# Expert weights copied per chunk and expert from one array into a ring of four buffers

**Trace summary.** How to read it: one execution, slowest core, us unless ns; L and a number is a source line. 1 busy time by engine, 2 the same in 40 slices (tenths; PEclk the granted TensorE clock), 3 DMA queues, 4 the chain that set the end, 5 groups by cost and what they waited for, 6 DMA issues and landing times.

```text
span 413.7 us, 14640 instructions
## 1 busy us (share of the span) xinstructions
PE 367.2 (89%) x5454; PEld 267.5 (65%) x5454; DVE 302.9 (73%) x748; ACT 278.8 (67%) x647; POOL 136.0 (33%) x327
## 2 busy tenths in 40 slices
PE   4857999999999876998889968899999999999995
PEld 1435766676666655766666656688667777777773
DVE  2976788888888757666676775566796777777775
ACT  2475776776767456777767774576867777777773
POOL 8034236344363243655656443850200000000000
PEclk9998799999999999999999998699999999999999
DMA  7145122212222232553343320500024031130300
GB/s 214 40 105 111 40 60 57 61 38 57 58 57 57 40 42 44 75 78 67 67 76 58 76 41 1 135 21 1 21 63 113 2 96 60 36 95 0 95 19 19
DMA packets 58982, 24.77 MB, mean 60 GB/s; under 512 B 53299, under 2 KB 57801, under 8 KB 58182
## 3 DMA queue, kind: packets, MB, share of 16 engines
q1 hardware_dynamic: 58586, 24.19, 26.5%
q0 software_dynamic: 96, 0.07, 0.2%
q10 hardware_dynamic: 268, 0.08, 0.1%
HBM read 10.06 MB, written 1.68 MB: 28 GB/s over the span
## 4 chain that ended last, share of the span: by engine, by line
PE 67%; DVE 16%; ACT 8%; issue 5%; DMA 2%; ACTq 0%; POOL 0%; DVEq 0%
PE score_banks L1829 5%; PE score_banks L1826 5%; PE score_banks L1827 5%; PE image_banks L1235 5%; PE image_banks L662 5%; PE score_banks L721 4%; PE score_banks L1815 3%; PE score_banks L1817 3%; PE score_banks L1816 3%; DVE negmax L852 3%; PE bank L739 2%; PE bank L1280 2%; PE bank L756 2%; PE score_banks L688 2%; ACT vals L1334 2%
## 5 line engine op out<-in xcount | busy, mean ns | idle before, releaser
L1978 DVE TENSOR_TENSOR hidden_lo<-hidden,hidden_hi 128x512 fp32r<-128x512 f32 x96 | 65.6, 685 | 22.5 <-ACT hidden_hi L1882 22.4
L1880 ACT ACTIVATE hidden<-score_banks 128x512 f32<-128x512 f32 x64 | 38.3, 599 | 23.8 <-PE score_banks L1817 18.5
L1829 PE MATMUL score_banks<-hidden_lo,w_hi 128*96 128x512 f32 x96 | 39.1, 407 | 2.0 <-DVE hidden_lo L1978 2.0
L1826 PE MATMUL score_banks<-hidden_hi,w_hi 128*96 128x512 f32 x96 | 39.1, 408 | 0.6 <-ACT hidden_hi L1882 0.6
L956 POOL TENSOR_TENSOR stack<-qk,ones 128x192 f16<-128x192 f32 x32 | 16.4, 512 | 70.8 <-DVE qk L893 69.9
L1827 PE MATMUL score_banks<-hidden_hi,w_lo 128*96 128x512 f32 x96 | 38.5, 401 | 0.0
L1882 ACT ACTIVATE hidden_hi<-score_banks 128x512 fp32r<-128x512 f32 x64 | 38.0, 593 | 0.0
L852 DVE TENSOR_REDUCE negmax<-score_banks 128x12 bf16<-128x768 f32 x32 | 30.4, 951 | 2.3 <-PE score_banks L688 1.5
L808 ACT ACTIVATE probsT<-score_banks 128x384 f32<-128x384 f32 x32 | 15.7, 490 | 24.0 <-PE score_banks L721 24.0
L1880 ACT ACTIVATE hidden<-bank 128x512 f32<-128x512 f32 x32 | 19.1, 598 | 17.7 <-PE bank L1817 16.1
L721 PE MATMUL score_banks<-perm,probs 128*128 128x128 f32 x192 | 29.3, 291 | 0.0
(11 more groups left out here) (214 smaller groups left out, 965.4 us busy)
## 6 DMA issues: line engine op xcount, KB each, us to landing
xT_all<-gate_scratch SPq DMA_DIRECT2D x8, 768.0 KB, 5.2
x_all<-in_x SPq DMA_DIRECT2D x4, 384.0 KB, 7.9
out<-moe_final SPq DMA_DIRECT2D x8, 192.0 KB, 2.0
qkT<-stack SPq DMA_TRANSPOSE x64, 2.7
w<-in_w SPq DMA_DIRECT2D x1, 579.0 KB
w<-in_w SPq DMA_DIRECT2D x1, 576.0 KB, 6.5
w_qkv<-in_w_qkv SPq DMA_DIRECT2D x2, 144.0 KB, 6.7
perm<-in_permutations SPq DMA_DIRECT2D x1, 256.0 KB, 2.8
```

Source lines behind the costliest of these rows:

```text
L1826: pe.matmul(y, w2_hi[:, m, :], hidden_hi[m % HBUF][:], start=(i == 0), stop=False)
L1829: last = pe.matmul(y, w2_hi[:, m, :], hidden_lo[m % HBUF][:], start=False, stop=(i == HC - 1))
L1880: nc.scalar.activation(hidden[m % 2][:], h_bank[m % HBUF], ACT.Gelu)
L1978: v.tensor_tensor(hidden_lo[m % HBUF][:], hidden[m % 2][:], hidden_hi[m % HBUF][:], ALU.subtract).then_inc(q["hidden_lo"], 1)
```

**Timings so far.**

| what | value |
|---|---|
| median of three runs | 419.25 us |
| the profiled execution | 415.46 us, its span 413.7 us |
| PE busy over the span | 367.2 us (89%) |
| DVE, ACT, POOL busy | 302.9, 278.8, 136.0 us |
| PE busy, 290 to 390 us of the span | 98.11 of 100 us |
| DMA share, 290 to 390 us | 0.22 |
| chain that ended last | PE 67%, DVE 16%, ACT 8% |

**Reference program.**

```python
scores = jnp.einsum('bsd,de->bse', x, gate_w) + gate_b
probs = jax.nn.softmax(scores, axis=-1)
topk_vals, topk_idx = jax.lax.top_k(probs, TOP_K)
mask = jnp.sum(jax.nn.one_hot(topk_idx, NUM_EXPERTS, dtype=probs.dtype), axis=-2)
masked = probs * mask
masked = masked / (jnp.sum(masked, axis=-1, keepdims=True) + 1e-09)
h = jax.nn.gelu(jnp.einsum('bsd,edh->ebsh', x, w1) + b1[:, None, None, :], approximate=False)
y = jnp.einsum('ebsh,ehd->ebsd', h, w2) + b2[:, None, None, :]
out = jnp.einsum('bse,ebsd->bsd', masked, y)
```

**Change tried.** The four split weight arrays become one array, with one block of 1344 floats on each of 128 partitions for each expert (high and low of the first matrix, high and low of the second). PE no longer reads it: for every pair of chunk and expert SP reads the expert's number from a table in SBUF and copies that block, 688 KB, into one of four buffers (`w_now`), 32 copies in all. The copy for expert e of chunk c+1 waits until expert e of chunk c has been used, and stands in SP's program among the stores and the gate loads. GpSimd clears the rows that the first matrix doesn't fill. The first attention layer's buffers are released before the expert stage's are laid out.

```diff
+BLOCK = 2 * HID + 2 * HC * C
+LOW1, HIGH2, LOW2 = HID, 2 * HID, 2 * HID + HC * C
+WRING = 4
...
-        w1_hi, w1_lo = (sb("w1_" + n, [K1, EXPERTS * HID], F32R) for n in ("hi", "lo"))
-        w2_hi, w2_lo = (sb("w2_" + n, [P, NH, C], F32R) for n in ("hi", "lo"))
+        w_split = sb("w_split", [P, EXPERTS, BLOCK], F32R)
+        visits = sb("visits", [1, CHUNKS * EXPERTS], I32)
...
+        nc.gpsimd.memset(s["w_split"][C:P, :, 0:2 * HID].bitcast(F32), 0.0).then_inc(s["block_zeroed"], 1)
+        pool.wait_ge(s["block_zeroed"], 1)
...
             for n in range(N):
                 a1["sp_stacks"](sp, n, n // 2, n % 2)
+            moe["first_weights"](sp)
             moe["sync"](sp)
...
     def pe_first(pe, c, m):
 
-        w = slice(m * P, (m + 1) * P)
-        pe.matmul(h_bank[m % HBUF], w1_hi[:, w], xT_hi[:, c, :], start=True, stop=False)
-        pe.matmul(h_bank[m % HBUF], w1_hi[:, w], xT_lo[:, c, :], start=False, stop=False)
-        pe.matmul(h_bank[m % HBUF], w1_lo[:, w], xT_hi[:, c, :], start=False, stop=True).then_inc(q["hidden_ps"], 1)
+        e, i = divmod(m, HC)
+        if i == 0:
+            at_least(pe, w_loaded[e], 16 * (c + 1))
+        high, low = (w_now[e][0:K1, at + i * P:at + (i + 1) * P] for at in (0, LOW1))
+        pe.matmul(h_bank[m % HBUF], high, xT_hi[:, c, :], start=True, stop=False)
+        pe.matmul(h_bank[m % HBUF], high, xT_lo[:, c, :], start=False, stop=False)
+        pe.matmul(h_bank[m % HBUF], low, xT_hi[:, c, :], start=False, stop=True).then_inc(q["hidden_ps"], 1)
...
+    def load_weights(sp, c, e):
+
+        at_least(sp, q["hidden_used"], NH * (c - 1) + HC * (e + 1))
+        expert = sp.value_load(visits[0:1, bass.ds(EXPERTS * c + e, 1)], min_val=0, max_val=EXPERTS - 1)
+        sp.dma_start(w_now[e][:].bitcast(F32),
+                     w_split[:].bitcast(F32)[:, bass.ds(expert, 1), :].rearrange("p e x -> p (e x)")).then_inc(
+                         w_loaded[e], 16)
+
+    def first_weights(sp):
+
+        sp.wait_ge(s["visits_loaded"], 16)
+        sp.wait_ge(s["w_split_done1"], 1 + MIDDLE)
+        sp.wait_ge(s["w_split_done2"], 1 + MIDDLE)
+        for e in range(EXPERTS):
+            load_weights(sp, 0, e)
+
     def sync_program(sp):
         store_gates(sp, 0)
         load_spread(sp, 0, 0)
         load_spread(sp, 1, 1)
+        load_weights(sp, 1, 0)
+        load_weights(sp, 1, 1)
+        load_weights(sp, 1, 2)
+        load_weights(sp, 1, 3)
         store_output(sp, 0, 0)
         store_gates(sp, 1)
         load_spread(sp, 2, 0)
+        for e in range(EXPERTS):
+            load_weights(sp, 2, e)
         store_output(sp, 1, 1)
         load_spread(sp, 3, 1)
         with sp.Fori(1, CHUNKS // 2 - 1) as cc:
             for k in range(2):
-                store_output(sp, 2 * cc + k, k)
-                load_spread(sp, 2 * cc + k + 2, k)
+                c = 2 * cc + k
+                for e in range(EXPERTS):
+                    load_weights(sp, c + 1, e)
+                    if e == 1:
+                        store_output(sp, c, k)
+                        load_spread(sp, c + 2, k)
+        for e in range(EXPERTS):
+            load_weights(sp, CHUNKS - 1, e)
         store_output(sp, CHUNKS - 2, 0)
         store_output(sp, CHUNKS - 1, 1)
```

More of the change, by code:

```diff
@@ L24 @@
 F32R = mybir.dt.float32r
+I32 = mybir.dt.int32
 ALU = mybir.AluOpType
@@ L87, in build @@
         b2_cols = w1[0:C, EXPERTS * HID + EXPERTS:]
-        w1_hi, w1_lo = (sb("w1_" + n, [K1, EXPERTS * HID], F32R) for n in ("hi", "lo"))
-        w2_hi, w2_lo = (sb("w2_" + n, [P, NH, C], F32R) for n in ("hi", "lo"))
+        w_split = sb("w_split", [P, EXPERTS, BLOCK], F32R)
+        visits = sb("visits", [1, CHUNKS * EXPERTS], I32)
+        visits_loaded, block_zeroed = sem("visits_loaded"), sem("block_zeroed")
         moe_hi, moe_lo = (sb("moe_" + n, [K1, CHUNKS, CHUNK], F32R) for n in ("hi", "lo"))
@@ L126, in build, with sb_early @@
         tables_set, bias_split = sem("tables_set"), sem("bias_split")
-        buffers = [attention_buffers(sb, layer) for layer in range(2)]
+        second_buffers = attention_buffers(sb, 1)
+        buffers = [None, second_buffers]
         s = locals()
-        setup = loads_and_tables(nc, sb, sem, a, s)
-        layers = [window_attention(nc, sb, sem, s), row_attention(nc, sb, sem, s)]
+        second = row_attention(nc, sb, sem, s)
+        with ExitStack() as early:
+            def sb_early(name, shape, dt=F32):
+                return early.enter_context(nc.sbuf_tensor(name, shape, dt))
+            buffers[0] = attention_buffers(sb_early, 0)
+            setup = loads_and_tables(nc, sb_early, sem, a, s)
+            layers = [window_attention(nc, sb_early, sem, s), second]
+        s["w_split_done1"], s["w_split_done2"] = layers[0]["q"]["w1_split"], layers[0]["q"]["w2_split"]
         whole_program(nc, s, setup, layers, experts(nc, sb, sem, s, out))
@@ L318, in sync_experts @@
         sp.dma_start(s["earlier"][:], a["earlier"].partition_broadcast(P)).then_inc(s["experts_loaded"], 16)
+        sp.dma_start(s["visits"][:], a["visits"]).then_inc(s["visits_loaded"], 16)
     def gpsimd_program(pool):
@@ L1551, in _ @@
             pool.wait_ge(w2_split, 1)
[L1553 to L1557, removed]
+            with pool.Fori(0, (B - 4) // 3) as i:
+                for j in range(3):
+                    for k in range(PER_IMAGE):
+                        a0["pool"](pool, 3 * i + (2 + j), k, (2 + j) % 3)
+                        split_weights(nc, s, q0, i, 2 * j + k)
             window_steps(pool, a0["pool"], N - 4, N - 3)
@@ L1647, in _ @@
             act.wait_ge(s["w1_loaded"], 16 * 2)
-            nc.scalar.activation(s["w1_hi"][:], s["w1"][:, 0:EXPERTS * HID], ACT.Copy).then_inc(w1_split, 1)
+            act.wait_ge(s["block_zeroed"], 1)
+            nc.scalar.activation(s["w_split"][0:K1, :, 0:HID],
+                                 s["w1"][:, 0:EXPERTS * HID].rearrange("k (e x) -> k e x", e=EXPERTS),
+                                 ACT.Copy).then_inc(w1_split, 1)
             window_steps(act, a0["act"], 3, 4)
             act.wait_ge(s["w2_loaded"], 16)
-            nc.scalar.activation(s["w2_hi"][:], s["w2"][:], ACT.Copy).then_inc(w2_split, 1)
+            nc.scalar.activation(s["w_split"][:, :, HIGH2:LOW2],
+                                 s["w2"][:].rearrange("p (e i) c -> p e (i c)", e=EXPERTS),
+                                 ACT.Copy).then_inc(w2_split, 1)
             window_middle(act, a0["act"])
@@ L1706, with split_weights @@
 SLICE1, SLICE2 = EXPERTS * HID // MIDDLE, NH * C // MIDDLE
[L1709 to L1713, removed]
+def split_weights(nc, s, q, e, n):
+    split = s["w_split"][:].rearrange("p e x -> p (e x)")
+    at1, at2 = e * BLOCK + n * SLICE1, e * BLOCK + n * SLICE2
+    nc.gpsimd.tensor_tensor(split[0:K1, bass.ds(at1 + LOW1, SLICE1)],
+                            s["w1"][:, bass.ds(e * HID + n * SLICE1, SLICE1)], split[0:K1, bass.ds(at1, SLICE1)],
                             ALU.subtract).then_inc(q["w1_split"], 1)
-    nc.gpsimd.tensor_tensor(lo[:, two], flat[:, two], hi[:, two], ALU.subtract).then_inc(q["w2_split"], 1)
+    nc.gpsimd.tensor_tensor(split[:, bass.ds(at2 + LOW2, SLICE2)],
+                            s["w2"][:].rearrange("p m c -> p (m c)")[:, bass.ds(e * HC * C + n * SLICE2, SLICE2)],
+                            split[:, bass.ds(at2 + HIGH2, SLICE2)], ALU.subtract).then_inc(q["w2_split"], 1)
 def is_chunk(c, number):
@@ L1728, in experts @@
     ident = s["ident"]
-    w1_hi, w1_lo, w2_hi, w2_lo, w_gate = (s[n] for n in ("w1_hi", "w1_lo", "w2_hi", "w2_lo", "w_gate"))
+    w_split, w_gate, visits = s["w_split"], s["w_gate"], s["visits"]
+    w_now = [sb(f"w_now{i}", [P, BLOCK], F32R) for i in range(WRING)]
+    w_loaded = [sem(f"moe_w_loaded{i}") for i in range(WRING)]
     b2_cols, xT_hi, xT_lo = (s[n] for n in ("b2_cols", "moe_hi", "moe_lo"))
@@ L1822, in pe_second @@
         y = y_bank[e % 2]
+        high, low = (w_now[e][:, at + i * C:at + (i + 1) * C] for at in (HIGH2, LOW2))
         at_least(pe, q["hidden_hi"], NH * c + m + 1)
@@ L1825, in pe_second @@
             at_least(pe, q["y_used"], EXPERTS * c + e - 1)
-        pe.matmul(y, w2_hi[:, m, :], hidden_hi[m % HBUF][:], start=(i == 0), stop=False)
-        pe.matmul(y, w2_lo[:, m, :], hidden_hi[m % HBUF][:], start=False, stop=False)
+        pe.matmul(y, high, hidden_hi[m % HBUF][:], start=(i == 0), stop=False)
+        pe.matmul(y, low, hidden_hi[m % HBUF][:], start=False, stop=False)
         at_least(pe, q["hidden_lo"], NH * c + m + 1)
-        last = pe.matmul(y, w2_hi[:, m, :], hidden_lo[m % HBUF][:], start=False, stop=(i == HC - 1))
+        last = pe.matmul(y, high, hidden_lo[m % HBUF][:], start=False, stop=(i == HC - 1))
         last.then_inc(q["hidden_used"], 1)
@@ L2140, in normalise_first @@
         normalise(v, nc.vector, c, q["xn_ready"])
-    return {"q": q, "pool": pool_program, "sync": sync_program, "dve": dve_program, "act": act_program,
```

(4 more changed lines are left out.)

**Estimate beforehand.** The prediction took PE, busy without gaps in the expert stage, as the bound, so its stops add to the end: 419.25 + 41 + 10.8 + 12.5 = 483.5, say 483 us, range 465 to 503.

**Effect.** The edit cost 14.1% of the run time.

The changed kernel took 478.84 us (median of 10 runs, 474.88 to 481.05) against 419.97 us before (10 runs, 416.89 to 424.46). The ratio is 1.141, with a 95% interval of 1.135 to 1.147. Some executions fall into a slower state, which the ratios in this document leave out and the medians do not, so a ratio can stand above 1 where the two medians do not. The profiled execution's span grew from 413.7 to 476.2 us.

A forecast was written before the change was run, and what follows sets the result against it.

The forecast's parts named there:

- The volume fits: Expert stage: 32 copies of 688 KB, about 2.6 us each at 279 GB/s, need 10.5 us of a 17 us chunk.
- Four stops at step 6 of chunks 3 to 6: At the first step of expert 2, PE stands still some 10.2 us in each of four chunks: 41 us.
- the path from the gate load's issue to the block's end: In chunks 3 to 6, the gate load lands 5.2 us after its issue and the block behind it 2.6 us later.
- The stop at the start of chunk 2: At its first step PE waits from 304.4 until expert 0's block lands near 315.2: 10.8 us more.
- No other stop: Expert stage: only five stops were counted, in chunks 2 to 6, with none at the start of chunk 3.
- The last chunk escaped: Last chunk of the expert stage: no stop, since all its copies precede the store.
- The clock, 2.5 us per stop: After each of five PE stops a lull also costs clock: 2.5 us each, 12.5 us in all.
- The rest costs nothing: Outside the stops: first copies and chunk 1's are issued early, the memset falls into GpSimd's idle time; nothing added.

**Why the prediction was right.**

The main cause of the 59 us is where the copies stand in SP's (SyncE's) program. A copy that TensorE needs next was queued behind a gate load, and that behind a store that waits for the previous chunk's final add (in chunk 2 behind the storing of the second batch of gates); TensorE stood still for over 9 us in five of the eight chunks. With all 32 copies kept and issued ahead of that store and gate load, the kernel took 419.5 us (ratio to the kernel before 1.004 to 1.013), against 420.9 for the kernel before on the same chip and 478.8 for the changed one. With the order kept and nine tenths of the copied bytes removed it still took 470.8 us. Of a stop of 9.3 us, 2.4 pass until the gate load is issued and 6.9 until the block behind it has landed. No run moved only the store or only the gate load, so their shares are read from the trace alone.

- *The volume fits.* Predicted from the bytes and the rate of the gate loads; shown by the run with the copies moved, where TensorE was busy 50 of 50 us while the DMA engines moved 220 GB/s. A cost of some 0.8% is left.
- *Four stops at step 6 of chunks 3 to 6, 10.2 us each.* A chunk has twelve steps, three for each expert, so step 6 is the first of expert 2. The places were right. Measured were 9.32, 9.23, 9.09 and 9.43 us, 37.1 in place of 41 us (the forecast's own rows give 10.35 a stop). The term that was too large is the path from the gate load's issue to the block's end, forecast as 5.2 us for the gate load and 2.6 for the block, 7.8 in all, and measured as 6.7 to 7.0. A whole block behind the gate load costs only some 1.4 us more than a small one (the five stops sum to 47.9 us with 672 KB copies and to 40.7 with 64 KB): in the windows in which the block moved the engines reached up to 421 GB/s, and the forecast had used the 279 GB/s of the gate loads, by which the block's 0.69 MB would in fact be 2.5 us.
- *The stop at the start of chunk 2, 10.8 us.* Measured 10.82 us. The mechanism was right: the second batch of gates has to be stored and read back ahead of the copy. That the figure agrees so well is luck. The path from the gate load's issue to the block's end was 6.95 us and not 7.8, the gate load was issued 0.3 us earlier than forecast, and the stop began at 303.19 and not at 304.4, which had been reckoned back from a later row with six steps of 1.4 us; in the kernel before chunk 2 starts at 303.28. These errors cancel.
- *No other stop.* This missed one, of 0.92 us. The copy for expert 0 of chunk 3 also stands behind a store, that of chunk 1, and a gate load, and the forecast put nothing there. Rows of the kernel before show that a stop was due: the same gate load is issued at 315.18 and chunk 3 starts at 320.92, 5.7 us later, while the path was forecast as 7.8 us. In the changed kernel it was 7.2 us (328.13 to 335.32). The last chunk escaped, as forecast. The first steps of chunks 2 and 3 and the gate load between them, in the timeline of the kernel before:

```profile
303.28 0.47 PE L1815 MATMUL score_banks<-moe_hi,w_hi 97*128 97x512 f32 x1
...
315.18 0.46 SPq L2084 DMA_DIRECT2D xT_all<-gate_scratch  x1
...
320.92 0.40 PE L1815 MATMUL score_banks<-moe_hi,w_hi 97*128 97x512 f32 x1
```

- *The clock, 2.5 us per stop.* In the eight microseconds after each long stop TensorE was granted 0.59 to 0.73 of full speed; the missing share of these eight microseconds sums to 14.2 us, 2.2 to 3.3 a stop, against 12.5 forecast. The 2.5 us a stop had been put without a working. After the stop of 0.92 us it stayed at 1.00. The Trainium skill, "TensorE: Matmul & The Clock Gate", section "What's actually happening", has an idle array fall to 1.2 GHz and busy matmuls release it to 2.4; the trace agrees, with 0.50 granted from 348 to 356 us and 1.00 again by 360.
- *The rest costs nothing.* The clear, the layout and the placement without any copy took 422.2 us, with a ratio to before of 0.999 to 1.024: a cost of up to 2.4% isn't excluded, but it is no part of the explanation.

Waits of 48.8 us and 14.2 us of clock make 63.0 us, and the profiled span grew by 62.5. The forecast loss was 41 + 10.8 + 12.5 = 64.3 us, with 3.9 us too much in the four stops and 0.9 and 1.7 us too little for the missed stop and the clock, so part of the agreement is errors that cancel. The medians rose by 58.9 us only, as the profiled execution before, at 415.46 us, lay 4.5 us below its median of 419.97; the forecast of 483 us was 4 us above the median of 478.84.

**What to carry to other kernels.**

In every trace here SyncE issued its transfers in the order of its program, so each one also waited for whatever the one ahead of it waited for. Write down for each transfer the moment at which its buffer comes free, the moment at which its data is needed, and what stands ahead of it in the program; here, once the copies were moved, the one for expert 2 of chunk 4 was issued at 340.58 and needed at 349.79, 9 us for a transfer of 3.6 us. In the changed kernel it was late only because a store of the previous chunk's result and a gate load stood in front. A stop of TensorE is to be priced with the half-speed stretch behind it: here 14 us on top of 49.

**What was not expected.**

Copies within SBUF ran faster than the gate loads. In the changed kernel, while the gate load and the first blocks moved (length, busy times, PEclk, DMA share, GB/s):

```profile
348.00:352.00 4.00, 0.00 (x0) 0.00 (x0) 0.00 (x0) 0.00 (x0) 0.00 (x0) 0.50 0.94 258
352.00:356.00 4.00, 2.37 (x6) 1.75 (x7) 0.00 (x0) 0.68 (x2) 0.00 (x0) 0.50 1.03 421
```

With the copies moved ahead, one took 3.6 us from issue to landing at the median. The Trainium skill, "DMA: Bandwidth & Descriptors", section "Anatomy of one DMA — SWDGE (gpsimd) path", gives about 2.0 us and the bytes over 436 GB/s for a DMA that GpSimd issues; for 688,128 bytes that is an estimate of 3.6 us. These copies are issued by SyncE and not by GpSimd, and their 3.6 us agrees with it.

With the expert's number a constant of the program, so without the register load ahead of each copy, the kernel was 8 us slower (486.5 against 478.8 us). The two were measured apart, and the intervals of their ratios to the kernel before, 1.143 to 1.172 and 1.135 to 1.147, overlap a little, but each of the four runs (481.36 to 488.35) was slower than all of the changed kernel's (up to 481.05). In the profiled execution 8.2 of the 10.3 us of longer span were lost before the first store, which was issued at 303.33 instead of 295.13. The first four copies are issued right behind the last transposing loads of the attention stage; without the register load they came at 245.40, 1.3 us behind the last of these (244.08), instead of 246.42, 2.4 us behind (243.98). The critical chains have for that last load, first in the changed kernel and then without the register load:

```profile
243.98 3.65 DMA qkT<-stack
```

```profile
244.08 4.45 DMA qkT<-stack
```

TensorE's clock then stood at 0.50 from 250 to 262 us in the run without the register load:

```profile
250.00:254.00 4.00, 3.67 (x40) 3.15 (x38) 0.53 (x3) 2.65 (x6) 0.79 (x2) 0.50 1.02 413
254.00:258.00 4.00, 2.95 (x14) 2.71 (x14) 0.95 (x2) 0.15 (x1) 1.90 (x3) 0.50 0.25 92
258.00:262.00 4.00, 4.00 (x35) 3.25 (x35) 1.72 (x7) 2.60 (x4) 0.00 (x0) 0.50 0.00 0
```

where the changed kernel still had 1.00 up to 254. From 246 to 282 us the missing part of the clock sums to 10.2 us in this run and to 3.4 us in the changed kernel. Why the clock fell so early stays open. That the copies crowded the transposing load is one candidate, but a weak one: in the kernel without any copy, and in the kernel before, one of these loads also took 4.2 us. No run with only the first four copies delayed was made. The waits for copies were also longer, 51.7 against 48.8 us.
